# Attention products of two ticks issued back to back in the expert half of an AdaLN block

**Trace summary.** How to read it: one execution, slowest core, us unless ns; L and a number is a source line. 1 busy time by engine, 2 the same in 40 slices (tenths; PEclk the granted TensorE clock), 3 DMA queues, 4 the chain that set the end, 5 groups by cost and what they waited for, 6 DMA issues and landing times.

```text
span 736.8 us, 12886 instructions
## 1 busy us (share of the span) xinstructions
PE 680.0 (92%) x4184; PEld 288.4 (39%) x4184; DVE 521.9 (71%) x1438; ACT 470.1 (64%) x994; POOL 288.0 (39%) x644
## 2 busy tenths in 40 slices
PE   5499898899999999999999999999999999999975
PEld 2134353454543332334334344343443433433433
DVE  3467676787689688877876886887777787687133
ACT  3146666666575577786676677668568676666721
POOL 5323336235161151162444436417327245144253
PEclk9659999999898799999999999999999999999997
DMA  2762452817328216515325335324261431140010
GB/s 79 192 200 66 136 132 63 251 54 225 97 66 224 70 36 205 162 35 162 113 64 162 91 88 173 88 81 134 73 165 59 137 106 48 34 108 27 2 54 16
DMA packets 81787, 78.76 MB, mean 107 GB/s; under 512 B 6580, under 2 KB 78388, under 8 KB 81720
## 3 DMA queue, kind: packets, MB, share of 16 engines
q1 hardware_dynamic: 81720, 77.93, 37.1%
HBM read 44.81 MB, written 32.52 MB: 105 GB/s over the span
## 4 chain that ended last, share of the span: by engine, by line
PE 76%; ACT 6%; DVE 6%; POOL 4%; issue 3%; DMA 3%; SPq 1%; POOLq 0%; DVEq 0%; ACTq 0%
PE pv_ps L959 21%; PE shared L916 18%; PE st_ps L933 17%; PE shared L998 7%; PE shared L1009 4%; ACT probs L793 3%; PE shared L1002 3%; DVE neg_max L1165 2%; PE shared L992 2%; PE shared L986 1%; PE st_ps L936 1%; DMA k_scratch<-k_parts 1%; ACT att_u L804 1%; DVE stats L1100 1%; DVE masked L1162 1%
## 5 line engine op out<-in xcount | busy, mean ns | idle before, releaser
L793 ACT ACTIVATE probs<-st_ps 128x512 f32<-128x512 f32 (+3 forms) x768 | 373.2, 545 | 151.6 <-PE st_ps L933 101.4
L1165 DVE TENSOR_REDUCE neg_max<-shared 128x1 f32<-128x512 f32 x512 | 327.4, 682 | 76.2 <-PE shared L916 72.3
L933 PE MATMUL st_ps<-qstk,kstk 75*128 75x512 bf16 (+3 forms) x768 | 261.9, 360 | 14.7 <-ACT probs L793 13.2
L916 PE MATMUL shared<-kstk,qstk 72*128 72x512 bf16 (+3 forms) x768 | 250.2, 367 | 9.6 <-DVE neg_max L1162 3.8
L959 PE MATMUL pv_ps<-probs,vpad 128*32 128x512 f32 (+3 forms) x1536 | 187.8, 561 | 0.7 <-ACT probs L793 0.7
L1162 DVE CUSTOM_DVE_ANT_0 masked<-shared,mask_q 128x128 bf16<-128x128 f32 (+3 forms) x256 | 113.4, 486 | 45.8 <-PE shared L916 44.6
L916 PEld LDWEIGHTS shared<-kstk,qstk 72*128 72x128 bf16 x768 | 74.2, 100 | 176.1 <-DVE neg_max L1165 72.1
L933 PEld LDWEIGHTS st_ps<-qstk,kstk 75*128 75x128 bf16 x768 | 75.4, 99 | 90.0 <-ACT probs L793 38.7
L635 POOL CAST max_cols<-neg_max 128x16 bf16<-128x16 f32 x48 | 9.4, 195 | 150.2 <-DVE neg_max L1165 89.9
L936 PE MATMUL st_ps<-mask_k,id_b 128*128 128x128 bf16 x256 | 56.0, 225 | 0.0
L959 PEld LDWEIGHTS pv_ps<-probs,vpad 128*32 128x32 f32 x1536 | 30.4, 108 | 65.3 <-ACT probs L793 35.9
(11 more groups left out here) (157 smaller groups left out, 634.6 us busy)
## 6 DMA issues: line engine op xcount, KB each, us to landing
qstk<-q_scratch SPq DMA_DIRECT2D x48, 288.0 KB
kstk<-k_scratch SPq DMA_DIRECT2D x48, 288.0 KB
q_scratch<-q_parts SPq DMA_DIRECT2D x33, 384.0 KB, 3.4
k_scratch<-k_parts SPq DMA_DIRECT2D x33, 384.0 KB, 4.4
w_post<-in_w_exp SPq DMA_DIRECT2D x8, 579.5 KB, 5.0
rows_post<-in_rows_exp SPq DMA_DIRECT2D x8, 384.0 KB, 3.4
w_in<-in_w_exp SPq DMA_DIRECT2D x8, 193.0 KB, 3.6
q_scratch<-q_parts SPq DMA_DIRECT2D x6, 192.0 KB, 4.3
```

The costliest lines, as they stand in the source:

```text
L793: nc.scalar.activation(probs[:, tick % PBUF, slot, lo:S], st_ps[:, (NJ * tick + slot) % RING, lo:S], ACT.Exp, scale=SCALE).then_inc(exp_do ...
L916: nc.tensor.matmul(dst[:, 0:keys], qstk[0:KROWS, h, t * P:(t + 1) * P], kstk[0:KROWS, h, 0:keys], start=True, stop=True).then_inc(s_full, 1)
L933: ins = nc.tensor.matmul(st_ps[:, i % RING, lo:S], kstk[0:KALL, h, key * P:(key + 1) * P], qstk[0:KALL, h, lo:S], start=True, stop=(b.step ...
L1165: ins = v.tensor_reduce(found, scores, AX.X, ALU.max, negate=True)
```

**Old kernel.**

- time, median of 3: 736.66 us (734.75 to 736.68)
- profiled execution: 738.62 us, span 736.8 us
- PE (TensorE) busy: 680.0 us, 92%
- DVE (VectorE) busy: 521.9 us, 71%
- ACT (ScalarE) busy: 470.1 us, 64%
- POOL (GpSimd) busy: 288.0 us, 39%
- granted TensorE clock, mean: 0.959 of full speed
- chain that ended last, by engine: PE 76%; ACT 6%; DVE 6%; POOL 4%; issue 3%; DMA 3%
- chain, costliest lines: L959 (P) 21%; L916 (S) 18%; L933 (T) 17%

**Computes.**

```python
h = _layernorm(x) * (1 + ca) + sa
x = x + ga * attention(h)                  # causal, 16 heads of 8 features, Wmix after it
h = _layernorm(x) * (1 + cb) + sb
def encoder_layer(x, ...):                 # one expert
    q, k, v = split(x @ iw.T + ib)         # 16 heads of 8 features, no mask
    o = softmax(q @ k.T / sqrt(8)) @ v
    x = layernorm(x + o @ ow.T + ob)
    ff = relu(x @ l1w.T + l1b) @ l2w.T + l2b     # 128 -> 512 -> 128
    return layernorm(x + ff)
x = x + gb * sum(gate weight * encoder_layer(h) for the best 2 of 4 experts)
```

**Patch.** In units of kind "B" the odd ticks issue no P. The even ticks issue two behind each other in slot 1: of the two ticks before (at tick 0, the last two of the unit before). The products themselves, their operands and their accumulation are the same. One projection (`q`), the second half of the first feed-forward layer (`ff2`, `ff3`) and the second layer (`out0` to `out3`), with the statistics and normalisation behind it, move to other ticks or slots, mostly odd ticks. Units of kind "A" are as before.

```diff
     "B": [
-        (2, 0, "loadB"), (6, 0, "q"), (7, 0, "k"), (8, 2, "q2"), (9, 2, "k2"),
+        (2, 0, "loadB"), (5, 3, "q"), (7, 0, "k"), (8, 2, "q2"), (9, 2, "k2"),
         (10, 0, "scrq"), (11, 0, "scrk"),
...
         (5, 3, "nm3"), (5, 3, "no3"), (8, 1, "x1"), (9, 3, "g4"), (8, 0, "x1T-"), (8, 0, "x1T"), (9, 0, "ff0"), (9, 2, "ff1"),
-        (10, 0, "ff2"), (10, 2, "ff3"),
-        (11, 2, "out0"), (12, 0, "out1"), (12, 2, "out2"), (13, 0, "out3"), (13, 1, "st4"), (13, 2, "ag4"),
-        (13, 2, "nm4"), (13, 2, "no4"), (15, 3, "fin"),
+        (11, 0, "ff2"), (11, 2, "ff3"),
+        (12, 2, "out0"), (13, 0, "out1"), (13, 1, "out2"), (13, 3, "out3"), (14, 0, "st4"), (14, 1, "ag4"),
+        (14, 1, "nm4"), (14, 1, "no4"), (15, 3, "fin"),
...
                 if (tick == 0 and not b.post) or (tick > 0 and not b.steps):
                     return
-                unit, s, knd = (b.u - 1, TICKS - 1, b.post) if tick == 0 else (b.u, tick - 1, b.steps)
+                unit, knd = (b.u - 1, b.post) if tick == 0 else (b.u, b.steps)
+                if knd == "B" and tick % 2:
+                    return
+                last = TICKS if tick == 0 else tick
+                for s in (last - 2, last - 1) if knd == "B" else (last - 1,):
+                    product_of(unit, s, knd)
+
+            def product_of(unit, s, knd):
+
                 g, key = s // T, s % T
```

**Predicted.** The prediction took TensorE to bound the kernel where the change acts: 736.7 us, less 12 for merged passages, plus 2.5 for new waits, gives about 727 us, range 720 to 738.

**After the run.** New time over old: 1.0132, so slower.

The changed kernel is slower: 746.24 us (median; 738.11 to 749.41) against 736.38 us of the kernel before (732.37 to 739.61), a ratio of 1.0132 with a 95% interval of 1.0092 to 1.0172.

The account below looks back on a forecast made before the run.

Parts of the forecast that it names:

- What bounds the stretch: Where the change acts, TensorE was taken to bound the kernel, busy 59.27 us of 60, VectorE 46.35, ScalarE 43.21.
- The price of a passage: Switching TensorE between score tiles and P: each merged pair saves 0.24 us, at most 15.4 us over 64 pairs.
- the 12 us of the sum: Expected saving in eight expert units: 64 merged pairs at some 0.2 us each, about 12 us.
- The allowance for new waits: Uneven even and odd ticks: four banks and moved products cover most, leaving 2 to 3 us of new waits in all.
- the closing stretch: The tail at the kernel's end: claimed to have the same work, with no time added or saved.
- VectorE's maxima and the four banks: Odd ticks: TensorE 1.7 us, VectorE's maxima 2.6 us; four banks let TensorE run ahead by more than 0.9 us.
- The way to the other side: Banks fail at ticks 1, 3, 15: 0.9 us lost each, eight units, 22 us against 12; about 746 us; slower 0.15.

**Why the prediction was wrong.**

The main cause: in each of the expert units that repeat unchanged, joining the attention products in pairs saves TensorE 1.86 us, and the change makes TensorE wait 2.76 us more for ScalarE, VectorE and GpSimd. Such a unit grew from 59.39 to 60.30 us, and the kernel from 736.38 to 746.24 us where about 727 us were forecast.

- **What bounds the stretch: right before, and no longer after.** TensorE was busy 59.27 of 60 us, and the prediction took that as leave to count only its work. After the change it is 57.69 us. An engine at 99% says what is on the path now, not how far behind it the next ones stand.
- **The price of a passage: right.** The prediction put 0.24 us on each joined pair if the four column groups stream side by side, and counted 0.2 us. One product takes 1.00 us with 0.10 us ahead of it, two of them apart 2.20 us; a pair takes 1.86 us with 0.10 us ahead of it: 0.24 us saved. By the gaps of TensorE that is 1.86 us a unit, which would make about 15 us in eight units, more than the 12 us of the sum. The Trainium skill says in "TensorEngine Tiling (Array Packing)", under Key Properties, that changing the tiling mode drains TensorE. The trace agrees as far as it goes: the way in and out costs 0.24 us, and two products of the same mode pay it once; no run shows that a drain is what costs it.
- **The allowance for new waits: this step failed.** The prediction allowed 2 to 3 us in all for waits, since four banks would let TensorE run ahead and the moved products would fill the odd ticks. It is 2.76 us in each unit, 13.8 us in the five like units alone. The prediction also took the closing stretch as unchanged; it grew by 1.3 us, and what lengthened it is open.
- **The wrong engine was checked.** The allowance was worked out from VectorE's maxima and the four banks alone. ScalarE has three banks; during a pair of 1.86 us it used them up and stood idle 0.75 us, and then had its exponentials together with the evictions of `k`, of `x1` and of the hidden layer, while TensorE, with no product in the odd tick, ran up against it. With half of the exponentials left out the unit after the change fell by 1.43 us, the one before by only 0.56 us, and the gap between the two closed to 0.04 us. An average load of 43 us in 60 hid that.
- **The moves were counted as filling, and one of them was a cost.** The moves alone, with one product per tick, lengthened the unit by 1.10 us, more than the pairs alone. The projection `q`, moved one slot ahead, put a subtraction of 1.16 us in front of the normalisation of `x1` on GpSimd, and TensorE waited for its rows. With the order on GpSimd alone put back in the changed kernel, the unit fell from 60.30 to 59.82 us. The pairing alone takes 59.84 us, 0.45 us more than before: without the bad move it still loses.
- **The way to the other side** was named with 746 us, which is the time that came, but by 0.9 us lost in each of the ticks 1, 3 and 15, which have little other work, with VectorE as the slow engine. Of the 2.76 us the largest parts, 0.99 and 0.94 us, lie in ticks 7 and 9, behind ScalarE and GpSimd; ticks 1, 3 and 15 have 0.11, 0.40 and 0.21 us. That the time agrees is chance.
- **The saving exists.** With the order on GpSimd put back and half of the exponentials and maxima left out, the unit took 57.19 us, while TensorE in the old order needs 59.39 - 1.79 = 57.6 us without any wait of its own.

What stays open: the medians differ by 9.9 us. From the second expert unit to the end, where the clock was alike, the two traces differ by 5.1 us: 4.55 us in the five like units, 0.77 us less in the last two, 1.3 us more behind them. Executions at the same mean granted clock of 0.959 took 745.0 us after and 738.62 and 739.15 us before, about 6 us apart, which fits. The rest goes with a lower clock in more of the executions after the change (0.955 to 0.970 against 0.959 to 0.973). It goes with the pairs and not with the moves: with only the pairs the middle of ten executions had 0.959, with only the moves four had 0.962 to 0.966, and the kernel before, run beside them, had 0.966 in the middle. How the pairs lower it is open. The single waits of tick 9 (0.66 us at the bank of `hid` and 0.28 us) were not taken away one by one either.

**What to carry to other kernels.**

Two bursts of the same kind behind each other save a passage, but their neighbours see one stall of double length: before merging, count the banks of each consumer against the length of the burst, and add what each engine has to do in the stretch right after it, evictions included, not its average load. In a static order sorted by place, an item that moves on one engine moves on all of them; look at the order of the idle engines too, because one of them (here GpSimd) can carry a chain that the busy one waits for. Where the clock scatters the whole time, compare a repeated unit at full clock: it showed differences of 0.1 us in 60. Do not multiply it by the number of units, though, before the first and last ones have been compared as well: here the last two gained where the others lost.

**What the runs showed of the hardware.**

The whole time of one unchanged kernel followed the mean granted clock closely: in 13 executions of the kernel before, 0.973 went with 729.4 to 730.0 us, 0.966 with 733.8 to 735.1 us and 0.961 with 735.7 to 735.9 us. Where the clock falls differs between executions even over the same work: from 160 to 231 us, where no pair has been issued yet and the kernel with only the pairing runs what the kernel before runs, its trace had a mean clock of 1.00, and that of the kernel before 0.95. With only the pairing it fell once late in the expert units, to 0.66 of the 2.4 GHz level on average over 5 us, part of it at the 1.2 GHz level, where the kernel before kept 1.00. TensorE had been busy 4.45 of the 5 us ahead of it, with an idle stretch of 1.48 us that ended at 620.93 us; in the kernel before it was busy 3.96 us from 615 to 620 us, and the clock stayed. The busy times of those stretches with only the pairing (columns as above):

```profile
615.00:620.00 5.00, 4.45 (x28) 1.35 (x20) 5.00 (x14) 3.37 (x8) 3.18 (x10) 1.00 0.02 1
620.00:625.00 5.00, 4.07 (x20) 1.66 (x24) 2.17 (x4) 1.62 (x3) 4.61 (x11) 0.66 0.43 117
```
